# Weights in the layout of their products, x in quarters, chunked by-token scores, shared expert on four banks, latents late

**Trace summary.** One profiled execution on the slowest core, in us unless ns is written; L12 is line 12 of the kernel. 1 busy time (PEld: TensorE's weight loads), 2 busy tenths in 40 slices (PEclk: granted clock), 3 DMA queues, 4 the chain that ended last, 5 costly groups with the idle time before them and its releaser, 6 DMA issues.

```text
span 487.5 us, 12305 instructions
## 1 busy us (share of the span) xinstructions
PE 452.4 (93%) x4356; PEld 333.2 (68%) x4356; DVE 414.1 (85%) x863; ACT 361.1 (74%) x960; POOL 308.3 (63%) x257
## 2 busy tenths in 40 slices
PE   2999999989799999999999999999999999898974
PEld 2656777757477777667777777777777777676663
DVE  4694767669899999999999999999999999999950
ACT  2664232266589898889888988888898888898862
POOL 1003423203598889788898988898889888432242
PEclk9999999999799999999999999999999999999999
DMA  9713643723889888898898899889999998999883
GB/s 262 221 41 89 198 132 128 253 78 98 227 211 277 252 232 257 240 266 251 266 254 238 255 267 270 219 258 252 266 272 266 271 268 249 262 259 261 241 227 111
DMA packets 58876, 109.01 MB, mean 224 GB/s; under 512 B 10160, under 2 KB 17472, under 8 KB 58688
## 3 DMA queue, kind: packets, MB, share of 16 engines
q1 hardware_dynamic: 56256, 106.78, 76.5%
q10 hardware_dynamic: 2560, 1.45, 1.0%
HBM read 14.23 MB, written 1.18 MB: 32 GB/s over the span
## 4 chain that ended last, share of the span: by engine, by line
PE 59%; DVE 14%; issue 9%; DMA 7%; SPq 7%; ACT 2%; DVEq 0%; POOLq 0%; POOL 0%; ACTq 0%
PE ps L446 18%; PE ps L491 16%; DVE zig L852 6%; SPq L264 6%; PE ps L392 6%; PE ps L515 5%; DVE prob L839 5%; PE ps L532 4%; PE ps L507 4%; DMA qk<-roped 3%; PE ps L394 2%; DMA acc<-x 1%; DMA spread<-comb 1%; PE ps L408 1%; DMA fastT<-zig 1%
## 5 line engine op out<-in xcount | busy, mean ns | idle before, releaser
L670 ACT ACTIVATE prob<-prob,negmax 128x1024 f32<-128x1024 f32 (+7 forms) x256 | 197.2, 772 | 33.1 <-DVE negmax L839 29.6
L839 DVE CUSTOM_DVE_ANT_0 prob<-ps,mask 128x1024 f32<-128x1024 f32 (+7 forms) x256 | 181.0, 742 | 20.1 <-PE ps L446 19.7
L852 DVE STREAM_TRANSPOSE zig<-prob 128x1152 f32<-128x1152 f32 x128 | 175.5, 1372 | 0.5 <-DMA fastT<-zig 0.3
L910 POOL TENSOR_TENSOR prod<-raw,rope 128x1024 f32<-128x1024 f32 x53 | 125.7, 2371 | 56.6 <-ACT raw L575 56.5
L446 PE MATMUL ps<-qk 64*128 64x512 f32 (+3 forms) x768 | 143.4, 505 | 11.1 <-ACT oT L575 3.8
L930 POOL TENSOR_TENSOR acc<-acc,scaled 128x256 f32<-128x256 f32 x128 | 93.5, 730 | 49.3 <-ACT scaled L575 44.3
L446 PEld LDWEIGHTS ps<-qk 64*128 64x128 f32 x768 | 68.0, 188 | 68.8 <-issue 51.7
L491 PE MATMUL ps<-later,latp 128*64 128x128 f32 x1728 | 104.9, 275 | 2.4 <-DMA later<-zig 2.4
L919 POOL TENSOR_TENSOR roped<-prod 128x512 f32<-128x512 f32 x64 | 84.1, 1315 | 32.3 <-DVE prod L740 27.7
L491 PEld LDWEIGHTS ps<-later,latp 128*64 128x64 f32 x1728 | 93.3, 137 | 8.3 <-DMA later<-zig 2.7
L575 ACT ACTIVATE scaled<-ps,rden 128x128 f32<-128x128 f32 x256 | 72.7, 365 | 21.8 <-PE ps L507 20.4
(11 more groups left out here) (106 smaller groups left out, 314.3 us busy)
## 6 DMA issues: line engine op xcount, KB each, us to landing
later<-zig SPq DMA_DIRECT2D x192, 288.0 KB, 4.8
fastT<-zig SPq DMA_DIRECT2D x64, 288.0 KB, 4.8
qk<-roped SPq DMA_DIRECT2D x32, 512.0 KB, 5.8
spread<-comb SPq DMA_DIRECT2D x64, 128.0 KB, 3.0
rope<-c_rope SPq DMA_DIRECT2D x1, 1536.0 KB, 11.9
acc<-x SPq DMA_DIRECT2D x2, 512.0 KB, 5.5
wq_raw<-wq ACTq DMA_DIRECT2D x1, 512.0 KB, 6.7
wo_raw<-wo ACTq DMA_DIRECT2D x1, 512.0 KB, 7.7
```

The lines of the kernel that those rows point to most:

```text
L670: nc.scalar.activation(row, row, ACT.Exp, bias=negmax[:, col:col + 1], scale=-1.0, accum_out=den[:, col:col + 1]).then_inc(exp_done, 1)
L839: nc.vector.tensor_tensor_reduce(row_sb(k, r), row_ps(k, r), mask[:, S - width:], -1.0, 3e38, ALU.add, ALU.min, accum_out=negmax[:, col:co ...
L852: nc.vector.transpose(zig[k % ZIGS][:, :, a].rearrange("p c b n -> p b c n"), prob[k % 2][a][:].rearrange("p (b c n) -> p b c n", b=QB + 1 ...
L910: nc.gpsimd.tensor_tensor(prod[:, e % 2], raw[:, e % 2].unsqueeze(2).broadcast_to([P, 2, 2, QW]), turns(e), ALU.mult).then_inc(rope_pool, 1)
```

**Starting point.**

| | before |
|---|---|
| time, median of 3 | 488.49 us (487.89 to 490.19) |
| profiled execution | 489.35 us, span 487.5 us |
| PE busy | 452.4 us (93%) |
| PEld busy | 333.2 us (68%) |
| DVE busy | 414.1 us (85%) |
| ACT busy | 361.1 us (74%) |
| POOL busy | 308.3 us (63%) |
| mean granted TensorE clock | 0.992 |

**Task.**

```python
xn = layernorm(x)
q  = xn @ wq.T                      # 16 heads of 64
c  = xn @ w_kv_down.T               # latent, 64
k, v = c @ w_k_up.T, c @ w_v_up.T
q, k = rope(q), rope(k)
attn = softmax(causal(q @ k.T / sqrt(64))) @ v @ wo.T
scores = sigmoid(xn @ gate.T)       # 16 experts in 4 groups
# best 2 groups by the sum of their top 2, then top 4 experts,
# weights normalised and times 2.5 -> combine [T, 16]
moe  = sum_e combine[:, e] * (silu(xn @ e_up[e]) @ e_down[e])
shared = silu(xn @ s_up) @ s_down   # 256 wide
out = x + attn + moe + shared
```

**Modification.**

- The host stores the weights in the layout in which the products read them, so wq, w_kup, wo, w_down and the gate are loaded as they are used. Their transposes on TensorE, the copies of the results on ScalarE and the copy of wk on GpSimd are gone. The factor 1/8 on wq moves into the scale of the row maximum.
- x is loaded first, in quarters, two on SyncE's queue and two on ScalarE's; all other loads but the identity are on SyncE's queue behind x, with wq and rope last.
- TensorE does the product of wv and wo first. The transposes of x and the by-token products alternate by chunks of 512 tokens.
- The shared expert uses four PSUM banks for its up products, so that two blocks are in flight.
- Ahead of the transposes of the combine weights TensorE does the whole shared expert and two up products of the experts; behind them come the latent products (transposed latents lT) and two more up products. The split of lT and wk into a high and a low part moves behind the routing steps on VectorE.

```diff
 SPREADS = 6
+X_BANKS, L_BANKS = [7, 0, 1, 2], [5, 6, 7, 4]
...
         @block.sync
         def _(sp):
             x_tiles = x.rearrange("b (i p) d -> p (b i) d", p=P)
-            for half in range(2):
-                tiles = slice(QB * half, QB * half + QB)
-                sp.dma_start(acc[:, tiles, :], x_tiles[:, tiles, :]).then_inc(in_x[half], 16)
-            sp.dma_start(wk_raw[:, :, 0, :], w_kup.rearrange("(c p) l -> p c l", p=P)).then_inc(in_wk, 16)
+            for q in range(2):
+                sp.dma_start(acc[:, 4 * q:4 * q + 4, :], x_tiles[:, 4 * q:4 * q + 4, :]).then_inc(in_x[q], 16)
+            sp.dma_start(woT[:], wo).then_inc(in_wv, 16)
+            sp.dma_start(wv_raw[:], w_vup).then_inc(in_wv, 16)
+            sp.dma_start(tok_w[:], w_token).then_inc(in_tok, 16)
+            sp.dma_start(up[:, E * EI:], s_up).then_inc(in_shared, 16)
+            sp.dma_start(down[:, ECH:, :], s_down).then_inc(in_shared, 16)
             sp.dma_start(lower[:], c_lower).then_inc(in_consts, 16)
             sp.dma_start(mask_raw[:], c_mask).then_inc(in_consts, 16)
-            sp.dma_start(down[:, 0:ECH, :], e_down.rearrange("(c f) i h -> (f i) c h", f=2)).then_inc(in_exp, 16)
-            sp.dma_start(down[:, ECH:, :], s_down.rearrange("(c p) h -> p c h", p=P)).then_inc(in_exp, 16)
-            sp.dma_start(up[:, E * EI:], s_up).then_inc(in_exp, 16)
-            sp.dma_start(up[:, 0:E * EI].rearrange("p (e i) -> p e i", i=EI),
-                         e_up.rearrange("e h i -> h e i")).then_inc(in_exp, 16)
+            for half in range(2):
+                sp.dma_start(wk_raw[LAT * half:LAT * half + LAT], w_kup).then_inc(in_wk, 16)
+            sp.dma_start(up[:, 0:E * EI], e_up).then_inc(in_exp, 16)
+            sp.dma_start(down[:, 0:ECH, :], e_down).then_inc(in_exp, 16)
+            sp.dma_start(wqT[:], wq).then_inc(in_wq, 16)
             sp.dma_start(rope[:], c_rope).then_inc(in_rope, 16)
...
         @block.tensor
         def _(pe):
-            def done(ins):
-
-                ins.then_inc(first_pe, 1)
-
-
-            pe.wait_ge(in_ident, 16)
-            pe.wait_ge(in_small, 16 * 3)
-            nc.tensor.transpose(ps[:, 0, 0:P], wd_raw[:], ident[:])
-            done(nc.tensor.transpose(ps[:, 0, P:P + E], gate_raw[:], ident[0:E, 0:E]))
-            pe.wait_ge(in_wq, 16)
-            for half in range(2):
-                for c in range(4):
-                    last = nc.tensor.transpose(ps[:, 1 + half, c * P:(c + 1) * P], wq_raw[:, 4 * half + c, :], ident[:])
-                done(last)
-            pe.wait_ge(wk_twice, 1)
-            for half in range(2):
-                for c in range(4):
-                    last = nc.tensor.transpose(ps[:, 3 + half, c * P:(c + 1) * P],
-                                               wk_raw[:, 4 * half + c, :, :].rearrange("p a l -> p (a l)"), ident[:])
-                done(last)
-
-            for b, bank in enumerate((7, 0, 1, 2)):
-                pe.wait_ge(ln_done, 4 * (b + 1))
-                if b:
-                    pe.wait_ge(first_act, b)
-                for c in range(4):
-                    last = nc.tensor.transpose(ps[:, bank, c * P:(c + 1) * P], xn[:, 4 * b + c, :], ident[:])
-                done(last)
-
-            pe.wait_ge(first_act, 9)
-            pe.wait_ge(first_dve, 2)
-            for i in range(TILES):
-                last = nc.tensor.matmul(ps[:, 3 + i // 4, i % 4 * (LAT + E):(i % 4 + 1) * (LAT + E)],
-                                        xT[:, i * P:(i + 1) * P], tokenT[:], start=True, stop=True)
-            done(last)
-
-            for c, bank in enumerate((7, 0, 1, 2)):
-                done(nc.tensor.matmul(ps[:, bank, :], wdT[:], xT[:, c * TB:(c + 1) * TB], start=True, stop=True))
-
-            pe.wait_ge(first_act, 11)
             pe.wait_ge(in_wv, 16 * 2)
             for half in range(2):
-                for c in range(4):
-                    last = nc.tensor.transpose(ps[:, 5 + half, c * P:(c + 1) * P], wo_raw[:, 4 * half + c, :], ident[:])
-                done(last)
-
-            for half in range(2):
-                pe.wait_ge(first_act, 16 + half)
                 for c in range(4):
                     for a in range(2):
                         rows = slice(HD * a, HD * a + HD)
                         last = nc.tensor.matmul(ps[rows, 3 + half, c * P:(c + 1) * P], wv_raw[rows, 4 * half + c, :],
                                                 woT[rows, 4 * half + c, :], start=True, stop=True)
-                done(last)
+                last.then_inc(mix_pe, 1)
+
+            def turn_x(b):
+                pe.wait_ge(ln_done, 4 * (b + 1))
+                for c in range(4):
+                    last = nc.tensor.transpose(ps[:, X_BANKS[b], c * P:(c + 1) * P], xn[:, 4 * b + c, :], ident[:])
+                last.then_inc(xT_pe, 1)
+
+            def by_token(b):
+                pe.wait_ge(xT_act, b + 1)
+                for c in range(4):
+                    i = 4 * b + c
+                    last = nc.tensor.matmul(ps[:, 3 + b, c * (LAT + E):(c + 1) * (LAT + E)],
+                                            xT[:, i * P:(i + 1) * P], tokenT[:], start=True, stop=True)
+                last.then_inc(tok_pe, 1)
+
+            pe.wait_ge(in_ident, 16)
+            turn_x(0)
+            turn_x(1)
+            pe.wait_ge(mix_act, 2)
+            pe.wait_ge(in_tok, 16)
+            for b in range(BLOCKS):
+                by_token(b)
+                if b + 2 < BLOCKS:
+                    turn_x(b + 2)
...
-            pe.wait_ge(in_exp, 64)
-            for b in range(BLOCKS + 1):
+            def up_shared(b):
                 for c in range(CH - ECH):
-                    if b == BLOCKS:
-                        break
-                    if b == 0:
-                        pe.wait_ge(first_act, 17)
-                    else:
-                        pe.wait_ge(shared_act, 2 * b + c - 1)
-                    nc.tensor.matmul(ps[:, 5 + c, :], up[:, (ECH + c) * P:(ECH + c + 1) * P],
+                    if b >= 2:
+                        pe.wait_ge(shared_act, 2 * (b - 2) + c + 1)
+                    nc.tensor.matmul(ps[:, X_BANKS[2 * (b % 2) + c], :], up[:, (ECH + c) * P:(ECH + c + 1) * P],
                                      xT[:, b * TB:(b + 1) * TB], start=True, stop=True).then_inc(shared_up, 1)
-                if b == 0:
-                    continue
-                pe.wait_ge(shared_act, 2 * b)
-                if b == BLOCKS - 1:
-
-                    pe.wait_ge(consts_cast, 1)
-                    pe.wait_ge(comb_done, 1)
-                    pe.wait_ge(first_dve, 3)
-                    for half in range(B):
-                        last = nc.tensor.transpose(ps[:, 7, half * P:(half + 1) * P],
-                                                   route[:, 1, half * P:(half + 1) * P], ident[:])
-                    last.then_inc(combT_pe, 1)
-                if b <= 2:
-                    pe.wait_ge(first_act, 17 + b)
+
+            def down_shared(b):
+                pe.wait_ge(shared_act, 2 * b + 2)
+                if b < 2:
+                    pe.wait_ge(tok_act, 2)
                 else:
-                    pe.wait_ge(shared_out_done, b - 2)
+                    pe.wait_ge(shared_out_done, b - 1)
                 for i in range(TB // P):
                     for c in range(CH - ECH):
-                        last = nc.tensor.matmul(ps[:, 3 + (b - 1) % 2, i * P:(i + 1) * P],
-                                                hid_shared[:, (b - 1) % 2, c, i * P:(i + 1) * P],
+                        last = nc.tensor.matmul(ps[:, 3 + b % 2, i * P:(i + 1) * P],
+                                                hid_shared[:, b % 2, c, i * P:(i + 1) * P],
                                                 down[:, ECH + c, :], start=(c == 0), stop=(c == CH - ECH - 1))
                 last.then_inc(shared_down, 1)
 
-
-            pe.wait_ge(first_dve, 6)
+            def up_expert(n):
+                nc.tensor.matmul(ps[:, n % 4, :], up[:, n % ECH * P:(n % ECH + 1) * P],
+                                 xT[:, n // ECH * TB:n // ECH * TB + TB], start=True, stop=True).then_inc(up_pe, 1)
+
+            def latents(c):
+                nc.tensor.matmul(ps[:, L_BANKS[c], :], wdT, xT[:, c * TB:(c + 1) * TB],
+                                 start=True, stop=True).then_inc(lT_pe, 1)
+
+            pe.wait_ge(in_shared, 32)
+            up_shared(0)
+            for b in range(BLOCKS):
+                if b + 1 < BLOCKS:
+                    up_shared(b + 1)
+                down_shared(b)
+            pe.wait_ge(in_exp, 32)
+            pe.wait_ge(shared_act, 2 * BLOCKS)
+            up_expert(0)
+            up_expert(1)
+            pe.wait_ge(consts_cast, 1)
+            pe.wait_ge(comb_done, 1)
+            for half in range(B):
+                last = nc.tensor.transpose(ps[:, 7, half * P:(half + 1) * P],
+                                           route[:, 1, half * P:(half + 1) * P], ident[:])
```

(183 more changed lines are left out.)

**Effect.** The kernel now needs 0.86% more time.

| | before | changed |
|---|---|---|
| time, median of 20 runs each | 488.75 us | 493.62 us |
| ratio to before | | 1.0086, 95% interval 1.0062 to 1.0110 |
| profiled execution | 489.35 us, span 487.5 us | 493.67 us, span 491.4 us |
| mean granted TensorE clock | 0.992 | 0.981 |

The change makes the kernel slower by 0.86%, about 4.2 us. The ratio leaves out the slow runs, those over 1.5% above the fastest of their kernel, so it is not the quotient of the medians. The forecast was 484.0 us, with a range of 480.5 to 488.0 us.

What follows compares the result with a forecast made beforehand. One chain from the load of x to the combine weights' broadcast was taken to bind the prologue. Gains of 1.5, 2.8 and 1.8 us, 6.1 us in all, gave 482.4 us; 1.5 us for the clock made 484.0 us, range 480.5 to 488.0.

Steps and rivals of the forecast that it cites:

- What bounds the prologue: Up to the routed experts' first product one chain from the load of x binds; time saved early should reach the end.
- x earlier by 1.5 us: Load of x, which held the chain until 7.47 us: with x in front on two queues, 1.5 us less.
- Only a quarter of the by-token products behind the last copy of x: By-token products, 3.77 us behind the last copy of x: chunk by chunk only 0.95 us stays, giving 2.8 us.
- The removed transposes are worth nothing of their own: Removed transposes and copies filled time in which TensorE and ScalarE waited for x; no gain counted for them.
- Routing steps keep their length: VectorE's routing steps, from the Exp at 21.70 to 37.85 us before: the sum had no term for a changed length.
- Transposes of the combine weights at once: They waited until 39.71 us behind the shared expert; with that started earlier and on four banks, 1.8 us gained.
- The clock behind it: TensorE idling before the combine weights and their broadcast may lower the clock, costing about 3 us; even odds, 1.5 us added.
- The named way to a slower kernel: Product of wv and wo waits until some 14 us, by-token scores end 1.3 us later, clock costs 3.4 us: 491.4 us.

**Why the prediction of a faster kernel was wrong.**

**Main cause.** The changed kernel takes 493.62 us against 488.75 us, because the chain from the load of x to the first gated product of the experts became longer at three places and shorter at one. That product starts 3.63 us later in the profile (49.90 against 46.27 us), and what follows takes as long as before within 0.7 us. The 3.63 us are the sum of four parts: the Exp of the gate scores 1.79 us later, the routing steps 1.80 us longer, their way to the issue of the combine weights to DRAM 1.95 us shorter, and from that issue to the first gated product 1.99 us longer. With all of x on SyncE's queue, GpSimd's adds held back until the combine weights were done and the latent products and splits moved forward, the rest of the change kept, the kernel took 485.68 us, a ratio to before of 0.9932 (0.9901 to 0.9963). These three causes are thus enough to explain the loss, and without them the change gives some 3.3 us of the 4.5 us forecast.

**What bounds the prologue.** The prediction said that one chain does, and that what it gives up reaches the end. This was right for the attention: from its first score product to the end it took 383.8 us before, 384.5 us after, and 383.1 to 385.4 us in the six other kernels. The experts in between can take some of it back, as said below of the clock.

**x earlier by 1.5 us.** The forecast let x, first on two queues, land sooner. This was wrong in its sign. The last quarter landed at about 9.5 us instead of 7.5 us, and at 8.8 to 9.95 us in four other kernels with these loads. It stood on ScalarE's queue while SyncE's queue, behind its own two quarters, moved 768 KB of wo and wv. With all four quarters on SyncE's queue, ahead of the weights, the last wait for x ended at 7.15 us, and this edit alone brought the time to 489.71 us (ratio 1.0018, 0.9986 to 1.0051). Being issued first put x ahead of the weights of its own queue only.

**Only a quarter of the by-token products behind the last copy of x.** The forecast gave 2.8 us for it, and the order did this: the Exp started 1.31 us behind the last copy of the transposed x, where it was 3.94 us before, 2.63 us less. But from the first normalised tile to the end of that copy it took 8.91 us (13.27 to 22.18) instead of 5.72 us (12.04 to 17.76), 3.19 us more, which is more than the 2.63 us won. The granted clock was 0.50 there, and a weight load of 128 columns took 333 ns instead of 192 ns. Where TensorE was kept busy with useless transposes, loads and order being the same, this stretch took 6.07 us at full rate, so all but some 0.35 us of the 3.19 us is the clock.

**The removed transposes are worth nothing of their own.** By the profile this was the step that failed worst: the forecast left out what they did for the clock, worth the 2.8 us (8.91 less 6.07) just told. The transposes of wq and wk had filled TensorE from 9.85 us until x was ready, and its weight loads fell from 226 ns in them to 138 ns in the last transposes of x. Without them TensorE idled from 12.0 to 14.5 us. Where 32 useless transposes filled part of its waits, the Exp came at 20.26 us, and at 20.18 us where the earlier x closed the gap. How long the low rate lasts varies: in four kernels with the same prologue the Exp came at 20.28, 21.69, 23.49 and 25.68 us, so the 1.79 us lost here is the figure of one profile. In the first two TensorE had idled 1.2 to 1.3 us before the transposes of x, and from the first normalised tile to the Exp it took 7.43 and 9.07 us; in the last two it had idled 2.5 to 2.6 us, and it took 10.22 and 11.80 us. The Trainium skill, TensorE: Matmul & The Clock Gate, Part 1, states that the same kernel has a different number of matmuls at the low rate from run to run. By that rule the prologue has no fixed price, and the traces agree: the weight loads of the by-token products took 186 to 192 ns in the fastest of the four and 288 to 338 ns in the slowest.

**Routing steps keep their length.** This step of the forecast failed by 1.80 us. The forecast moved 16.15 us of VectorE's steps without asking what would now run beside them. The earlier shared expert put all four of GpSimd's adds of 512 elements beside them instead of one, and the stretch took 17.95 us. With the adds behind the routing it took 15.47 us in both kernels that were built so. A step of 0.42 us took 1.38 us when it started beside an add of 1.34 us. The Trainium skill, SBUF — State Buffer, Who interferes with whom, says that a VectorE instruction with two inputs in SBUF and a GpSimd instruction that reads SBUF exclude each other, the second to issue waiting for the first. By that rule a step loses what is left of the add that it meets, and the trace agrees: the step ends 0.29 us behind the add, and the four adds, 5.6 us long in all, cost 2.48 us (17.95 less 15.47).

**Transposes of the combine weights at once.** The forecast gave 1.8 us for having the shared expert out of their way. This was right: they started 0.14 us behind the last routing step instead of 1.86 us, 1.72 us less.

**Latents late.** The forecast's sum had no term for the latent products and their splits, now behind the combine weights, and they cost 1.99 us. The splits of lT and wk on VectorE ended at 49.99 us, 7.5 us behind the issue of the combine weights, where the broadcast had let the first product start after 5.47 us before. The broadcast that the chain of waits names had landed at 49.48 us, and with all of x on one queue it had landed 0.98 us before the first product, so it was not what held it. With the latents in front of the last two up products, and wk copied and split first, it took 6.07 us, and 5.59 us together with the other two edits.

**The clock behind it.** The forecast named the risk that TensorE, idle before the combine weights and before their broadcast, falls to the low rate, at even odds and 3 us. In the profile of the changed kernel it did not come true there: between 46 and 60 us the granted clock is 1.00, and the first gated product and the scores are 56.99 us apart (57.43 us before). In five of the six experiments it did, and it took 58.5 to 59.9 us, 1.5 to 2.9 us longer than in the changed kernel. This is one reason why neither the useless transposes alone (492.89 us) nor the adds held back alone (492.48 us) can be told from the changed kernel by their time. How the loss divides among its causes in the median time stays open; in the profile it divides as the sum above.

**The named way to a slower kernel.** The forecast had 491.4 us for the case that the product of wv and wo waits for its 768 KB until some 14 us. It did not: the product ran from 8.67 to 12.00 us, and TensorE then waited 2.54 us for x. That 491.4 us lies near the measured time is luck.

**What to carry to other kernels.**

- Work that only fills a wait of TensorE may hold up its clock for the products behind it. Before taking it away, look what fills the wait then; if nothing does, the next products may run at 1.2 GHz, as here between 15 and 21.5 us.
- When work moves in front of a chain of small VectorE steps, look what GpSimd gets to do beside them, and put what is not urgent behind the chain.
- A load on a second queue shares the DMA engines with whatever the first queue holds: here the last quarter of x landed some 2 us later for it. What is needed first goes ahead of everything else on the queue that holds the rest, and the last piece is the one to watch.

**What the runs showed of the hardware.**

- The granted clock reads 1.00 from the start of a trace until its first fall, also where TensorE is at the low rate: before 12 us the weight loads of 128 columns took 226 ns in the kernel before, against 138 ns later on, at a reading of 1.00 both times. In the kernel with the latent products moved ahead of the transposes of the combine weights, the weight loads of the by-token products took 288 to 338 ns up to 25 us, and the reading was 1.00 there too. At the start of a kernel the weight loads tell the rate, and the reading does not.
- Also a step of VectorE with one input can be held by a GpSimd add. With 32 useless transposes on TensorE, which moved the steps against the adds, the step over 128x256 elements behind the prefix sums started 0.18 us behind an add of 1.28 us and took 1.25 us. With the adds held back until the routing was done, it took 0.29 us.
